# State-space layer with a routed feed-forward: the last batch's scans in two halves of the tokens

### Which function is being tuned?

```python
def attn(x):                                   # x: (8, 512, 128), 256 channels, 16 states
    xi, z = split(x @ W_in)
    xc = silu(causal_conv4(xi) + conv_b)
    dt_r, Bp, Cp = split(xc @ W_x, [64, 80])
    dt = softplus(dt_r @ W_dt + b_dt)
    h = 0
    for each token:                            # h: (256, 16)
        h = exp(dt * A) * h + dt * Bp * xc
        y = sum over states of h * Cp
    return ((y + xc * D) * silu(z)) @ W_out

def ffn(x):
    w = softmax scores of 8 experts, the top 2 kept and renormed
    y = sum over experts of w[e] * (silu(x @ wg[e]) * (x @ wu[e])) @ wd[e]
    return y + (silu(x @ swg) * (x @ swu)) @ swd

x = x + layernorm(attn(layernorm(x)))
x = x + layernorm(ffn(layernorm(x)))
```

### What does the change do?

Of the last batch, a unit is now two states of 256 tokens, and the 32 units go through the first 256 tokens (16 units, both halves of the channels), then through the second 256. VectorE scans a unit with two instructions of 256 tokens, keeps the last value of each in `carry` by a small reduction, and starts the second half from it. ScalarE writes a unit's discounts with two instructions of 256. So item 7 takes the sums of the first 16 units alone. In the opening, VectorE makes all weight splits (`round_*` and `rest_of_*`) ahead of the first product `make_u(0, 0)`, `skip_diagonals` comes behind it, GpSimd makes `make_u(0, 1)` ahead of the first u*B, and one load moves behind the first `store_bc`. Elsewhere the written orders of all engines differ in many places; the work of the other batches is the same.

```diff
+        def unit(b, k):
+            return (k // NS, k % NS, 0) if b < NB - 1 else (k // 8 % 2, 2 * (k % 8), k // 16)
+        def units_until(i, h):
+            return UNITS * i + NS * (h + 1) if i < NB - 1 else UNITS * (NB - 1) + NS * (i - NB + 1) + NS // 2 * (h + 1)
...
             def discount(b, k):
...
+                    for j in range(2):
+                        last = A.activation(states(s_ps[:, n % BANKS])[:, j], dt[:, h, half_tokens(t)], ACT.Exp,
+                                            scale=a_neg[:, h, s + j:s + j + 1])
...
             def scan(b, k):
...
+                h, s, t = unit(b, k)
+                if t == 1:
+                    dve.wait_ge(carried, k - NS + 1)
+                for j in range(2):
+                    last = V.tensor_tensor_scan(states(h_of)[:, j], states(s_ps[:, n % BANKS])[:, j], states(hb[:, n % SLOTS])[:, j],
+                                                carry[:, h, s + j:s + j + 1] if t else 0.0, ALU.mult, ALU.add)
+                last.then_inc(scan_done, 1)
+                if t == 0:
+                    dve.wait_ge(scan_done, n + 1)
+                    V.tensor_reduce(carry[:, h, s:s + 2], states(h_of)[:, :, L // 2 - 1:L // 2], AX.X, ALU.add).then_inc(carried, 1)
...
             def opening():                      # VectorE
-                stats_x(0); weave_taps(); round_gate(); skip_diagonals(); stats_x(1); round_up()
-                rest_of_gate(); make_u(0, 0); rest_of_up(); scan(0, 0); times_c(0, 0); scan(0, 1); scan(0, 2)
+                stats_x(0); weave_taps(); round_gate(); rest_of_gate(); stats_x(1); round_up(); rest_of_up()
+                make_u(0, 0); skip_diagonals(); scan(0, 0); scan(0, 1); times_c(0, 0); scan(0, 2); scan(0, 3)
...
             def closing():                      # VectorE
-                scan(7, 30); times_up(6, 8); times_c(7, 30); scan(7, 31); times_up(6, 9); times_c(7, 31)
-                gate_y(7, 1); times_up(6, 10); gate_y(8, 1); times_up(6, 11); stats_o(7); times_up(6, 12)
-                times_up(6, 13); add_x(7); stats_x1(7); stats_f(6); split_tokens(7); times_up(7, 0)
+                add_x1(5); gate_y(7, 1); times_up(6, 1); times_c(7, 20); scan(7, 21); times_up(6, 2)
...
+                split_tokens(7); stats_f(6); times_up(7, 0); times_up(7, 1); scan(7, 31); times_up(7, 2)
+                times_c(7, 30); add_x1(6); router_max(7); times_up(7, 3); times_c(7, 31); times_up(7, 4)
+                router_weights(7); times_up(7, 5); gate_y(8, 1); times_up(7, 6); stats_o(8); times_up(7, 7)
```

More of the change, by code:

```diff
@@ L157, in home @@
         def home(stage, i, h=None):
-            if i == NB:
+            if i == NB and (stage, h) != ("yT", 0):
                 return second_half[stage]
@@ L392, in bu @@
             def bu(b, pair):
-                n, h, s = UNITS * b + 2 * pair, pair // (NS // 2), 2 * pair % NS
+                n, (h, s, t) = UNITS * b + 2 * pair, unit(b, 2 * pair)
                 if s == 0:
-                    pool.wait_ge(u_ready, NH * b + h + 1)
+                    pool.wait_ge(*u_done(NH * b + h))
                 if s % GS == 0:
@@ L400, in bu @@
                     pool.wait_ge(pool_sum_done, pool_units(n + 2 - SLOTS))
-                G.tensor_tensor(hb[:, n % SLOTS:n % SLOTS + 2], u[:, h].unsqueeze(1).broadcast_to([P, 2, L]),
-                                b_all[:, s:s + 2], ALU.mult).then_inc(bu_ready, 1)
+                at = hb[:, n % SLOTS:n % SLOTS + 2]
+                if b < NB - 1:
+                    G.tensor_tensor(at, u[:, h].unsqueeze(1).broadcast_to([P, 2, L]), b_all[:, s:s + 2],
+                                    ALU.mult).then_inc(bu_ready, 1)
+                else:
+                    G.tensor_tensor(at.rearrange("p u (s l) -> p (u s) l", s=2),
+                                    u[:, h, half_tokens(t)].unsqueeze(1).broadcast_to([P, 4, L // 2]),
+                                    b_all[:, s:s + 4, half_tokens(t)], ALU.mult).then_inc(bu_ready, 1)
             def times_c(b, k):
-                n, s = UNITS * b + k, k % NS
+                n, (h, s, t) = UNITS * b + k, unit(b, k)
                 pool.wait_ge(c_loaded[s // GS], 16 * (b + 1))
                 pool.wait_ge(scan_done, n + 1)
-                G.tensor_tensor(hb[:, n % SLOTS], hb[:, n % SLOTS], c_all[:, s], ALU.mult).then_inc(pool_hc_ready, 1)
+                if b < NB - 1:
+                    G.tensor_tensor(hb[:, n % SLOTS], hb[:, n % SLOTS], c_all[:, s], ALU.mult).then_inc(pool_hc_ready, 1)
+                else:
+                    if t == 0:
+                        pool.wait_ge(carried, k + 1)
+                    G.tensor_tensor(states(hb[:, n % SLOTS]), states(hb[:, n % SLOTS]), c_all[:, s:s + 2, half_tokens(t)],
+                                    ALU.mult).then_inc(pool_hc_ready, 1)
             def weigh(i, j):
@@ L444, in iteration @@
                 scales_o(nxt)
+                times_c(ahead, 5)
                 bu(ahead, 5)
-                times_c(ahead, 5)
+                weigh(cur, 9)
                 bu(ahead, 6)
-                weigh(cur, 9)
                 make_u(ahead, 1)
@@ L560, in discount @@
             def discount(b, k):
-                n, h, s = UNITS * b + k, k // NS, k % NS
+                n, (h, s, t) = UNITS * b + k, unit(b, k)
                 table(EXP)
@@ L843, in scan @@
                 h_of = hb[:, n % SLOTS] if on_pool(k) else s_ps[:, n % BANKS]
-                V.tensor_tensor_scan(h_of, s_ps[:, n % BANKS], hb[:, n % SLOTS], 0.0, ALU.mult, ALU.add).then_inc(scan_done, 1)
+                if b < NB - 1:
+                    V.tensor_tensor_scan(h_of, s_ps[:, n % BANKS], hb[:, n % SLOTS], 0.0, ALU.mult, ALU.add).then_inc(scan_done, 1)
+                    return
+                h, s, t = unit(b, k)
[5 more added lines that the diff above has]
+                last.then_inc(scan_done, 1)
+                if t == 0:
+                    dve.wait_ge(scan_done, n + 1)
+                    V.tensor_reduce(carry[:, h, s:s + 2], states(h_of)[:, :, L // 2 - 1:L // 2], AX.X, ALU.add).then_inc(carried, 1)
             def times_c(b, k):
-                n, s = UNITS * b + k, k % NS
-                if k < NS and all(on_pool(t) for t in range(s - s % GS, s)):
+                n, (h, s, t) = UNITS * b + k, unit(b, k)
+                if b == NB - 1 or k < NS and all(on_pool(t) for t in range(s - s % GS, s)):
                     dve.wait_ge(c_loaded[s // GS], 16 * (b + 1))
                 dve.wait_ge(scan_done, n + 1)
-                V.tensor_tensor(hb[:, n % SLOTS], s_ps[:, n % BANKS], c_all[:, s], ALU.mult).then_inc(vec_hc_ready, 1)
+                if b < NB - 1:
+                    V.tensor_tensor(hb[:, n % SLOTS], s_ps[:, n % BANKS], c_all[:, s], ALU.mult).then_inc(vec_hc_ready, 1)
+                else:
+                    V.tensor_tensor(states(hb[:, n % SLOTS]), states(s_ps[:, n % BANKS]), c_all[:, s:s + 2, half_tokens(t)],
+                                    ALU.mult).then_inc(vec_hc_ready, 1)
             def gate_y(i, h):
-                b, at = batch(i), blocks(i) if h else slice(0, NQ)
-                n = UNITS * b + NS * (h + 1)
+                b, at, n = batch(i), blocks(i), units_until(i, h)
                 dve.wait_ge(vec_sum_done, vec_units(n))
@@ new lines, in opening @@
+                times_c(0, 2); scan(0, 4); times_c(0, 3); scan(0, 5); times_c(0, 4); scan(0, 6); scan(0, 7)
+                times_c(0, 6); scan(0, 8); times_c(0, 7); times_c(0, 8); scan(0, 9); scan(0, 10); scan(0, 11)
+                times_c(0, 10); scan(0, 12); times_c(0, 11); times_c(0, 12); scan(0, 13); scan(0, 14)
+                scan(0, 15); times_c(0, 14); scan(0, 16); times_c(0, 15); times_c(0, 16); scan(0, 17)
+                scan(0, 18); times_c(0, 18); scan(0, 19); gate_y(0, 0); scan(0, 20); times_c(0, 19)
@@ new lines, in opening @@
+                scan(0, 21); times_c(0, 20); scan(0, 22); scan(0, 23); times_c(0, 22); scan(0, 24)
+                scan(0, 25); times_c(0, 24); scan(0, 26); times_c(0, 26); scan(0, 27); times_c(0, 27)
+                scan(0, 28); scan(0, 29); times_c(0, 28); scan(0, 30); times_c(0, 30); scan(0, 31); scan(1, 0)
+                times_c(0, 31); scan(1, 1); times_c(1, 0); gate_y(0, 1); scan(1, 2); stats_x(2); scan(1, 3)
+                times_c(1, 2); scan(1, 4); times_c(1, 3); scan(1, 5); stats_o(0); times_c(1, 4); scan(1, 6)
@@ new lines, in opening @@
+                scan(1, 7); times_c(1, 6); add_x(0); times_c(1, 7); scan(1, 8); times_c(1, 8); scan(1, 9)
+                scan(1, 10); scan(1, 11); times_c(1, 10); scan(1, 12); times_c(1, 11); times_c(1, 12)
+                scan(1, 13); scan(1, 14); stats_x1(0); times_c(1, 14); scan(1, 15); scan(1, 16)
+                times_c(1, 15); scan(1, 17); times_c(1, 16); scan(1, 18); split_tokens(0); times_c(1, 18)
+                router_max(0); gate_y(1, 0); router_weights(0); scan(1, 19); times_up(0, 0); scan(1, 20)
@@ new lines, in opening @@
```

(77 more changed lines are left out.)

412 lines of the change are left out of this document (186 added, 226 removed).

### What did one profiled run look like?

One profiled execution on the slowest core, in us unless ns is written; L12 is line 12 of the kernel. 1 busy time (PEld: TensorE's weight loads), 2 busy tenths in 40 slices (PEclk: granted clock), 3 DMA queues, 4 the chain that ended last, 5 costly groups with the idle time before them and its releaser, 6 DMA issues. The chain is left out here.

```text
span 641.0 us, 10666 instructions
## 1 busy us (share of the span) xinstructions
PE 578.5 (90%) x3570; PEld 463.0 (72%) x3570; DVE 581.5 (91%) x1087; ACT 516.8 (81%) x765; POOL 561.4 (88%) x393
## 2 busy tenths in 40 slices
PE   7694777899998999999999999999999988899896
PEld 5263664677776886787777786888678777788795
DVE  4799999999999999999999999999999999985543
ACT  4684788698998999889988999889989887874552
POOL 1499979899899999999999999999999999975444
PEclk9799898799999999999999999999999989999899
DMA  8691740345005810284025700392006700100000
GB/s 227 252 373 66 304 157 17 136 196 198 1 18 161 336 67 2 86 311 182 2 84 179 301 17 2 120 359 100 2 0 236 327 1 2 33 2 1 18 2 16
DMA packets 28438, 78.41 MB, mean 122 GB/s; under 512 B 4160, under 2 KB 19680, under 8 KB 20192
## 3 DMA queue, kind: packets, MB, share of 16 engines
q1 hardware_dynamic: 28384, 77.74, 32.8%
HBM read 75.11 MB, written 2.62 MB: 121 GB/s over the span
## 5 line engine op out<-in xcount | busy, mean ns | idle before, releaser
L401 POOL TENSOR_TENSOR hb<-u,b_all 128x1024 f32<-128x1024 f32 x128 | 304.7, 2388 | 15.8 <-PE y_ps L1171 8.8
L844 DVE TENSOR_TENSOR_SCAN s_ps<-s_ps,hb 128x512 f32<-128x512 f32 x184 | 221.5, 1218 | 6.3 <-ACT s_ps L572 3.5
L572 ACT ACTIVATE s_ps<-dt,a_neg 128x512 f32<-128x512 f32 x256 | 169.1, 685 | 33.7 <-DVE hb L851 23.4
L506 ACT ACT_TABLE_LOAD x136 | 174.5, 1283 | 3.1 <-PEq L1449 0.7
L1171 PE MATMUL y_ps<-ident,hb 128*128 128x128 f32 x1024 | 145.0, 277 | 10.5 <-DVE hb L851 8.1
L1171 PEld LDWEIGHTS y_ps<-ident,hb 128*128 128x128 f32 x1024 | 121.1, 143 | 32.0 <-DVE hb L851 10.8
L415 POOL TENSOR_TENSOR act<-act,w_feat 128x512 f32<-128x512 f32 (+1 forms) x99 | 114.7, 1161 | 21.8 <-DVE act L923 16.5
L851 DVE TENSOR_TENSOR hb<-s_ps,c_all 128x512 f32<-128x512 f32 x184 | 122.5, 677 | 1.0 <-DVE s_ps L844 0.5
L625 ACT ACTIVATE silu_g<-g_ps 128x512 f32<-128x512 f32 (+3 forms) x126 | 69.1, 549 | 53.8 <-PE g_ps L1216 51.1
L923 DVE TENSOR_TENSOR act<-silu_g,u_ps 128x512 f32<-128x512 f32 (+3 forms) x126 | 77.9, 618 | 23.3 <-PE u_ps L1216 16.4
L408 POOL TENSOR_TENSOR hb<-hb,c_all 128x512 f32<-128x512 f32 x72 | 92.2, 1283 | 0.7 <-DVE hb L844 0.7
(11 more groups left out here) (165 smaller groups left out, 820.4 us busy)
## 6 DMA issues: line engine op xcount, KB each, us to landing
b_all<-bc_dram SPq DMA_DIRECT2D x32, 1024.0 KB, 7.7
c_all<-bc_dram SPq DMA_DIRECT2D x32, 1024.0 KB, 5.8
xln<-in_L_attn_x_dram SPq DMA_DIRECT2D x8, 256.0 KB, 2.8
x<-in_L_attn_x_dram SPq DMA_DIRECT2D x8, 256.0 KB, 2.8
out_dram<-y_out SPq DMA_DIRECT2D x7, 256.0 KB, 5.7
c_all<-in_L_ffn_wg_dram SPq DMA_DIRECT2D x1, 704.0 KB, 6.4
c_all<-in_L_ffn_wu_dram SPq DMA_DIRECT2D x1, 704.0 KB, 4.7
w_down<-in_L_ffn_wd_dram SPq DMA_DIRECT2D x1, 704.0 KB, 13.4
```

The source lines that it names most:

```text
L401: G.tensor_tensor(hb[:, n % SLOTS:n % SLOTS + 2], u[:, h].unsqueeze(1).broadcast_to([P, 2, L]), b_all[:, s:s + 2], ALU.mult).then_inc(bu_r ...
L506: A.preload_act_table_set(name)
L572: A.activation(s_ps[:, n % BANKS], dt[:, h], ACT.Exp, scale=a_neg[:, h, s:s + 1]).then_inc(dA_ready, 1)
L844: V.tensor_tensor_scan(h_of, s_ps[:, n % BANKS], hb[:, n % SLOTS], 0.0, ALU.mult, ALU.add).then_inc(scan_done, 1)
```

### What were the times without the change?

| | |
|---|---|
| time, median of 3 | 643.0 us (642.76 to 643.13) |
| the profiled execution's own time | 642.78 us |
| its span | 641.0 us |
| VectorE busy | 581.5 us (91%) |
| TensorE busy | 578.5 us (90%) |
| GpSimd busy | 561.4 us (88%) |
| ScalarE busy | 516.8 us (81%) |
| u*B on GpSimd (L401) | 128 of 2388 ns |
| scans on VectorE (L844) | 256 of 1213 to 1218 ns |
| discounts on ScalarE (L572) | 256 of 685 ns |

### What did the forecast say?

VectorE was taken to bound the kernel until the last scan, TensorE's tile pace behind it. From 643 us, minus 7 (26 of shorter tail less 19 of later last scan) and 1 for the opening: 635 us, 629 to 641 in 8 of 10.

### Faster or slower?

The edit hardly moved the run time (+0.48%).

| | before | after |
|---|---|---|
| time, median | 642.2 us | 644.5 us |
| ratio | 1 | 1.0048 (1.0038 to 1.0057) |
| profiled span | 641.0 us | 642.4 us |
| VectorE busy | 581.5 us | 588.0 us |
| ScalarE busy | 516.8 us | 521.7 us |

A forecast was written before the change was run, and what follows sets the result against it.

The forecast's parts named there:

- such a price in its sum: On VectorE in the last batch: 32 extra scans cost 5 us, 16 carries with their drain 4 us.
- the gain that was set against it: At the kernel's end: the tail behind the last scan shortens by 26 us, against 19 us of later last scan.
- 11 of work moved ahead of the last scan: On VectorE: tiles of items 6 and 7, 4 us; item 7's norms, split and routing and item 6's last norm, 7.
- 1 us of waits absorbed: On VectorE ahead of the last scan: of 20 us added, perhaps 1 us goes into waits, leaving 19.
- VectorE was taken as full until the last scan: Near the end: VectorE busy 19.75 of 20 us until the last scan, then about half idle while TensorE sets the pace.
- the span should end some 37 us behind the last scan instead of 63: Tail behind the last scan: ten tiles of item 7, fourteen of item 8, 29 us, plus about 8 for norm and store.
- the pace of 1.19 us: Behind the last scan: TensorE sets the pace, one half-width feed-forward tile every 1.19 us.
- The opening: At the start: earlier splits let the first scan start 1 to 2 us sooner, of which about 1 us lasts.
- The strongest way to the other side: Short scans chain VectorE to its drain and ScalarE's doubled discounts: 16 us lost, 644 us; slower overall had chance 0.09.

### Why was the prediction wrong?

The forecast was 635 us and faster; the change made the kernel slower, 644.5 us against 642.2 in medians, ratio 1.0048 (1.0038 to 1.0057), 3.1 us.

**The main cause.** Scanning the last batch in pieces of 256 tokens puts 6.5 us of extra instructions on VectorE (588.0 us busy against 581.5) in a stretch that begins where VectorE is full (19.65 of 20 us at 540 to 560 us), and they pass into the end. With each unit scanned by one instruction again and no last values kept, everything else as changed, the kernel took 0.9951 of the time before: 6.2 us below the changed kernel. With the same extra instructions put into the old kernel, old orders and whole units, it took 1.0106, 6.8 us more. So the price is 6 to 7 us, and what halves and new orders bring without it is 3.1 us. The difference is the 3 us lost. The prediction had such a price in its sum, and at 9 us it was even too high; what it had wrong is the gain that was set against it.

**What held, and what held by luck.** The last scan was forecast 19 us later and started 19.8 us later (596.9 against 577.1), but its terms are off and cancel. The forecast was 20 us of added work for VectorE, 9 for the halving and 11 of work moved ahead of the last scan, less 1 us of waits absorbed. VectorE's busy time ahead of the last scan grew by 14.1 us (564.5 against 550.4), and its waits there grew by 5.7 us (32.4 against 26.7). The halving cost 6.7 us and not 9: 0.25 us more for each unit of the first half and 0.17 for each of the second. Most of the waits (4.7 us) come from a bound that did not hold to the end: VectorE was taken as full until the last scan, from 19.75 of 20 us at 540 to 560 us, but from 560 us to the last scan it worked 14.4 of 17.1 us in the kernel before and 29.5 of 36.9 in the changed one, with TensorE busy 17.1 and 36.3. The last two scans now stand in VectorE's order behind tiles that come at TensorE's pace.

**The step that failed: "the span should end some 37 us behind the last scan instead of 63".** This tail was counted as 24 tiles of 1.19 us, 29 us, and 8 us for the last norm and store. It ended 45.5 us behind it (642.4 - 596.9), where the kernel before has 63.9: a gain of 18.4 us, not 26, against the 19.8 us by which the last scan moved. Of the 8.5 us missing, 4.2 lie between the last scan and the end of the last product with C, from where the 24 tiles had been counted: products with C, tiles and item 6's output stand there. 4.6 lie in the tiles: from 601.1 to the last tile at 634.8 us are 33.6 us, not 29; item 8's gating, norms, out projection, transpositions and routing go through the same engines in between, and 1.19 us is the pace of undisturbed tiles alone. The trace of the kernel before has this already: its 28 tiles of items 7 and 8 took 38.7 us from the first start to the last, where the prediction says 33, and in the changed kernel they took 39.4. The last norm and store took 7.6 us, not 8. The old tail of 63 us had been measured with all this in it and the new one built from a per-tile rate, so a part of their difference was no gain.

**What stood behind that step.** The prediction took an early y of item 7 for an early feed-forward. Its y was gated in full at 556.7 instead of 580.5 us, but its first tile came at 595.4 against 594.6, behind item 6's fourteen tiles in the same two banks. Item 6 had itself been split 7.2 us later (546.1 against 539.0), and with it TensorE's work piled up: at 520 to 560 us it issued 190 matmuls where it had issued 221. Without the price on VectorE (one scan per unit, no kept values) it issued 219 there, the split came 4.1 us sooner, at 542.0, and item 7's first tile at 590.3. From item 6's split on, the changed kernel is 5.7 us shorter (96.3 against 102.0 us). More than a few us were not to be had there, since TensorE already was busy 19.9 of 20 us at 560 to 580 us before.

**Causes put aside.** One wait of TensorE looks like the culprit, 3.2 us for the first half of item 7's gated y at 532 us. With that transposition moved behind item 5's last tiles the ratio was 1.0068 (1.0044 to 1.0091), which is not faster than the changed kernel, and TensorE stood 4.2 us for a silu instead. The amount of TensorE's work in the tail is not the sole limit either: with 56 matmuls of 0.12 us left out for items 7 and 8, 6.7 us, the ratio fell by 0.0038 only, 2.4 us. The prediction let TensorE alone set the pace of 1.19 us; in the trace the way of one bank from VectorE's product to TensorE's next up product and back is 1.19 us as well. ScalarE's doubled discounts show about 1 us, not clear of noise: with them made single as well, the ratio went from 0.9951 to 0.9935, within the intervals. TensorE's granted clock does not explain the loss either: its mean is 0.967 against 0.969 before, and at 520 to 540 us it was 0.83 both in the changed kernel and with one scan per unit, which took 6.2 us less.

**The opening.** It was forecast that the first scan starts 1 to 2 us sooner and that 1 us lasts. It started 1.7 us sooner, and none lasted: the third batch's first gated y came at 226.5 us in both, and with VectorE's splits put back in their old place the ratio was 1.0049 (1.0030 to 1.0068), beside 1.0048. So the term of 1 us was nothing measurable.

**The strongest way to the other side** had been named as VectorE chained to its own drain and to ScalarE, each unit losing 0.5 us more, 644 us in all. That the time is near is luck: 16 us on top of the forecast of 635 would be 651. The mechanism is there only in small. ScalarE was waited for 0.2 us before the scans of 256 tokens, all told. Each of the 16 small reductions starts 0.04 us after the scans that it reads have ended, where an instruction that waits for nothing starts some 0.09 us before the end of the one ahead; that is an estimate of 0.13 us of drain each, 2 us in all, and it is a part of the 6.7.

**What stays open.** Even without the price, item 6's split is 3.1 us later than before (542.0 against 539.0), which the rewritten orders must hold. About 2 us of it can be put down, by durations alone, to one scan, one product with C and one gating that now stand ahead of the split; no run isolated them or the rest, nor was the halving tried with an order that runs item 6's start ahead of the first-half scans.

### What carries over to other kernels?

Cutting a stage so that its successor can start sooner pays only if the successor's own queue is empty then: look where the first instruction behind the cut part will stand in line, here behind fourteen tiles of the item ahead, and not when its input is ready. Price the cut on the engine that is full in that stretch: here 6.5 us of extra instructions came out as 6.2 and 6.8 us at the end. Compare an old tail and a new one by the same method, both measured or both counted; a steady rate per tile leaves out all that is woven between the tiles (33 us counted, 39 measured).

### What did the runs show of the hardware?

A scan of 512 elements took 1.22 us and one of 256 took 0.68 (0.74 where it starts from a kept value), 2.1 ns for each element; a product of two operands took 0.68 and 0.42 us, 1.0 ns for each. Both leave about 0.15 us that does not shrink with the size. In the Trainium skill, "DVE: opcode table, instruction layouts, handler registers and perf-mode slots", section "6. Datapath and trigger behaviour", the built-in scan "runs at half throughput"; the trace agrees, 2.1 ns against 1.0. The Trainium skill, "VectorE: DVE Perf Modes", section "The TRN2 errata — SBUF-src ops pay a fixed extra latency per instruction", has (N+151)/0.96 ns for an fp32 `tensor_tensor` add, measured there at 512 and 2048 elements. Worked out from it for the products here, as an estimate, that is 691 ns for 512 and 424 for 256; the trace has 683 and 420.

The fixed part overlaps with the next instruction, so what a cut adds to VectorE is less than the durations say: two scans and a carry held it 1.38 us where one scan held it 1.13. An instruction that reads the output of the one ahead loses this overlap: a scan of 512 that starts at 559.56 and takes 1.22 us lets the next one start at 560.69, 0.09 us before its end, while the carry starts at 506.25, 0.04 us after the end of the scans (504.95 + 1.26).

After TensorE had stood for 3.2 us, its clock was at the lower level for some 6 us. The timeline of TensorE in the changed kernel:

```profile
533.76 0.63 PE L1272 MATMUL g_ps<-x1T_hi,w_gate_lo 128*128 128x512 f32 x1
534.19 0.63 PE L1273 MATMUL g_ps<-x1T_hi,w_gate_hi 128*128 128x512 f32 x1
534.62 0.63 PE L1271 MATMUL u_ps<-x1T_lo,w_up_hi 128*128 128x512 f32 x1
...
540.45 0.39 PE L1272 MATMUL u_ps<-x1T_hi,w_up_lo 128*128 128x512 f32 x1
540.67 0.39 PE L1273 MATMUL u_ps<-x1T_hi,w_up_hi 128*128 128x512 f32 x1
```

At 534 us they start 0.43 us apart, 512 columns at 1.2 GHz, and at 540 us 0.22 us apart, 512 at 2.4 GHz; the granted clock of 520 to 540 us is 0.83. The twelve matmuls of four products there took 5.3 us (533.17 to 538.45); at 0.22 to 0.24 us each they would take some 2.8. The Trainium skill, "TensorE: Matmul & The Clock Gate", section "Part 1: The HAM clock gate", has the same two levels, the lower as the default state that activity releases; the trace agrees as far as a stand precedes the fall. With one scan per unit TensorE stood 1.9 and 0.8 us there and the lower level came too. No run here took the clock's share apart from the wait's.
